# Window bounds between the first edge tiles, a ring of ten buffers, delayed early groups and halved base products in a graph network kernel

## The chip, the cores and the metric

The kernel runs on one core of one Trainium2 chip. The metric is the device time of one execution in microseconds, the median of several runs. The core has five engines, which run their own instruction queues in order and wait for each other by semaphores: TensorE (PE in the profile), VectorE (DVE), ScalarE (ACT), GpSimd (POOL) and SyncE (SP), which only issues DMA transfers here. POOL issues the indirect DMAs, the gathers.

## The reference

Four stages, each added to the residual x of 3125 nodes by 256 features. There are 50000 edges, sorted by destination.

```
x = x + gat(layernorm(x), [src, dst], direction, W_forward, W_reverse, attn)   # 4 heads of 64
x = x + ffn(layernorm(x))       # 6 experts, top 2, three products of 256x256 each
x = x + rgcn_two_layers(layernorm(x), [src, dst], edge_type, edge_weight)      # 8 bases, 16 types
x = x + routed_ffn(layernorm(x))                                               # 32 experts, argmax

gat:  messages = h_fwd[src] * dir[:, 0:1] + h_rev[src] * dir[:, 1:2]
      scores = leaky_relu(messages @ attn.T, 0.2); weights = softmax over the edges of a destination
      out[dst, head] += messages * weight[head]
rgcn: H = x @ (sum_b att[type, b] * basis[b]);  msg = H[src, type] * edge_weight
      agg = segment_sum(msg, dst) / count;  out = agg + x @ root + bias, then layer norm and relu
```

## The kernel before, in words

The edges are cut into ET = 391 tiles of 128. The kernel has these stages, one after the other.

**Tables (0 to about 70 us).** The nodes are normalized and multiplied with the two direction weights; the rows of 138 floats go to gat_table in DRAM. VectorE also reduces the destinations of each edge tile to their least and greatest node (tile_bounds), and SyncE writes these to DRAM and reads them back to all partitions (emm, semaphore bounds_back).

**Window bounds.** From them VectorE works out, in a list of some fifty small operations on up to 392 columns (lines 1422 to 1490), where each tile's window of nodes begins, which groups of tiles overlap, and whether the data fit the windows at all. Each is issued with steps.step, which waits for its end. It ends in two signals (windows_done) and in tables that the loops read.

**Edge loop of the first layer.** One slot i for each tile, and TAIL = 18 more. POOL gathers the 128 rows of tile i into gat_ring, which has U = 6 buffers (lines 655 to 658; a gather waits for m_used of the tile six before it). ACT copies the reverse half, scaled, into rev, six buffers (line 772); DVE combines it with the forward half to msg (line 1529, which signals m_used). Every fourth slot DVE builds one-hot rows for the degrees of the nodes (degrees, lines 1497 and 1499) and PE sums them up. GE = 14 tiles make a group, of which there are EG = 28. When the last tile of group g is through, its steps begin, each a fixed number of slots late: maximum of the scores (0, with PE at 1, DVE at 2, PE at 3), difference (4), exponential on ACT (5), then two visits a slot, each of one tile: DVE builds coefficients (late 6, line 1571), PE multiplies (late 7, line 1058). PE ends with a copy by ACT (late 15, line 784), a transposition (16), and ACT's raw_sums (late 17, lines 756 to 762), which SyncE stores to gat_sums. group_at(slot, late) and visits_at(slot, late) say which group is at which step in a slot. ACT's first raw_sums waits for pad_stored: SyncE has then filled gat_sums' padding, sorted_x and the four aggr tables with zeros, 20 MB in six transfers that it issues from 84 us on. Edge types and coefficients for the later layers (edge_types, edge_coefs) are made in chunks of 32 tiles every 16 slots, by chunk_at.

**Long way.** A loop over all tiles follows for data that don't fit the windows; with these data it goes round once, with one edge tile (lines 793 to 803 on ACT). ACT waits ahead of it until all group sums are stored. Then the sums come back from DRAM, and the experts' stage follows (about 640 to 1125 us).

**Two relational layers (about 1128 to 1685 and to 2250 us).** POOL gathers the 256-float rows of each tile into ring, RING = 14 buffers (line 700). DVE builds coefficients for 8 bases by 12 nodes (line 1777), up to CSL = 24 tiles ahead, PE multiplies (line 1258). HE = 7 tiles make a half group, two of them a pair. Behind the first half group of each pair PE runs the base products of the pair before (pair_product, products, line 1198: 8 bases by 2, 32 passes) into bank 4, in one go. ACT copies the result, SyncE adds it to the aggr tables and reads the tile's parts back, and DVE makes the layer's output of a node tile (tile_out, lines 1743 to 1770). DVE has tile_out in its order behind every second half group of coefficients. After the routed experts' blocks, the output is stored.

The order of each engine's work is written out by hand; nothing is scheduled by a planner.

## Time and profile before

| | |
|---|---|
| median of 3 runs | 2427.0 us (2421.72 to 2430.02) |
| the profiled execution | 2427.46 us, of which its span is 2425.6 us |
| PE busy | 1835.2 us, 76% of the span |
| DVE busy | 1084.8 us, 45% |
| ACT busy | 693.3 us, 29% |
| POOL busy | 1288.5 us, 53% |
| mean granted clock of PE | 0.841 of full speed |

The profile is of one execution. Busy time of an engine is the time in which an instruction of it ran; issuing a DMA from SP isn't counted, an indirect DMA on POOL is. Shares are averages over stages which have different limits, so a stage has to be read by itself. Of the time in which an engine was idle the profile says what ended it: an instruction of another engine, a DMA, or "issue", which is none that it shows.

### The profile page before, as it was taken

The numbers are of one execution on the slowest core, as the hardware profiler recorded it, in microseconds if no ns is written. First come the engines' busy times: TensorE is split into PE (matmuls) and PEld (weight loads), VectorE is DVE, ScalarE is ACT, GpSimd is POOL, SyncE is SP. The second block draws the span as 40 slices with busy tenths as digits, with TensorE's granted clock in tenths as the row PEclk, the third lists the DMA queues.
The fourth block names the chain that finished last, engine by engine and source line by source line (L and its number), as shares of the span: only waits on it lengthen the run. The fifth ranks groups of instructions, "written<-read, shape, count | busy, mean of one in ns | idle before, by whom it ended". The sixth has DMA issues, their size and how long they took to land.

```text
span 2425.6 us, 33455 instructions
## 1 busy us (share of the span) xinstructions
PE 1835.2 (76%) x9451; PEld 1450.5 (60%) x9451; DVE 1084.8 (45%) x3822; ACT 693.3 (29%) x1628; POOL 1288.5 (53%) x1329
## 2 busy tenths in 40 slices
PE   3146665555599999996988999996899998997272
PEld 3034443333376776774877787784778887885151
DVE  4456776666323333323243433433254545545243
ACT  2133333333233333332222222221332323322020
POOL 0367777777050000002777777772777777772424
PEclk9566675655699999998999899897999999998596
DMA  3762222222500000001444444443344444443455
GB/s 104 235 203 64 63 62 66 63 65 64 184 17 22 1 22 11 1 12 51 119 127 132 133 127 140 130 129 115 115 126 123 137 123 125 127 129 94 165 160 163
DMA packets 164673, 245.56 MB, mean 101 GB/s; under 512 B 32870, under 2 KB 130924, under 8 KB 164124
## 3 DMA queue, kind: packets, MB, share of 16 engines
q0 software_dynamic: 52544, 137.02, 20.9%
q1 hardware_dynamic: 111964, 106.44, 13.7%
q8 instruction: 92, 1.51, 0.3%
q14 instruction: 73, 0.60, 0.1%
HBM read 188.49 MB, written 54.85 MB: 100 GB/s over the span
## 4 chain that ended last, share of the span: by engine, by line
PE 47%; DMA 19%; POOL 13%; DVE 7%; issue 7%; ACT 3%; SPq 2%; DVEq 0%; POOLq 0%; ACTq 0%
PE bank L1198 16%; PE bank L1258 9%; DMA region_m<-h_table,src_idx 7%; POOL region_r L649 6%; POOL region_m L649 6%; DMA region_r<-gat_table,src_idx 5%; PE bank L1097 5%; PE bank L1128 5%; PE bank L1109 4%; SPq L451 2%; DMA region_b<-sorted_x 2%; PE bank L1244 1%; DMA aggr<-region_o 1%; DVE region_b L1497 1%; POOL sorted_x L707 1%
## 5 line engine op out<-in xcount | busy, mean ns | idle before, releaser
L649 POOL DMA_INDIRECT region_m<-h_table,src_idx x782 | 793.3, 1014 | 245.5 <-issue 175.2
L649 POOL DMA_INDIRECT region_r<-gat_table,src_idx x391 | 381.4, 975 | 224.1 <-issue 93.3
L1258 PE MATMUL bank<-region_b,region_m 128*128 128x96 f32 x3128 | 425.2, 289 | 85.2 <-DMA region_m<-h_table,src_idx 78.7
L1258 PEld LDWEIGHTS bank<-region_b,region_m 128*128 128x128 f32 x3128 | 393.9, 201 | 123.5 <-issue 121.9
L1198 PE MATMUL bank<-region_m 128*128 128x256 f32 x1856 | 456.0, 408 | 4.6 <-ACT region_m L887 4.6
L1198 PEld LDWEIGHTS bank<-region_m 128*128 128x128 f32 x1856 | 381.5, 209 | 63.1 <-issue 5.4
L1743 DVE TENSOR_TENSOR region_m<-region_m 128x256 f32<-128x256 f32 x50 | 21.5, 431 | 485.7 <-DMA region_m<-aggr 485.7
L772 ACT ACTIVATE region_b<-region_r,region_b 128x69 f32<-128x69 f32 x391 | 137.1, 353 | 332.5 <-DMA region_r<-gat_table,src_idx 332.2
L1058 PE MATMUL bank<-region_a,region_m 128*65 128x128 f32 x836 | 197.4, 391 | 38.6 <-DVE region_a L1571 31.5
L1777 DVE SCALAR_TENSOR_TENSOR region_b<-iota_n,rel_l,region_a 128x96 f32<-128x96 f32 x782 | 192.5, 312 | 75.6 <-PE bank L1258 61.0
L688 POOL COPY idx<-src_idx 128x1 int32 x2 | 1.1, 560 | 421.7 <-issue 421.7
L1058 PEld LDWEIGHTS bank<-region_a,region_m 128*65 128x65 f32 x836 | 134.1, 196 | 94.2 <-issue 63.6
L1529 DVE SCALAR_TENSOR_TENSOR region_m<-region_r,region_b 128x69 f32<-128x69 f32 x391 | 112.0, 288 | 172.0 <-ACT region_b L772 169.7
L919 ACT ACTIVATE region_m<-bank 128x512 f32<-128x512 f32 x224 | 121.0, 592 | 224.9 <-PE bank L1258 224.9
L1646 DVE SCALAR_TENSOR_TENSOR x_res<-bank,wsel,x_res 128x256 f32<-128x256 f32 x150 | 66.7, 480 | 211.8 <-PE bank L1128 211.8
L1030 PE MATMUL bank<-region_b 128*128 128x25 bf16 x391 | 27.4, 185 | 147.4 <-DVE region_b L1499 147.3
L863 ACT ACTIVATE bank<-zeros 128x512 f32<-128x512 bf16 x240 | 134.1, 593 | 7.6 <-POOLq L679 3.9
L1571 DVE SCALAR_TENSOR_TENSOR region_a<-iota_n,region_b,region_a 128x128 f32<-128x128 f32 x418 | 127.3, 344 | 1.3 <-ACT region_a L778 1.3
L1097 PE MATMUL bank<-region_m 128*128 128x320 f32 x400 | 122.0, 462 | 2.1 <-ACT region_m L819 2.1
L1030 PEld LDWEIGHTS bank<-region_b 128*128 128x128 bf16 x391 | 18.8, 105 | 170.7 <-DVE region_b L1499 169.9
L1109 PE MATMUL bank<-region_m 128*128 128x320 f32 x400 | 113.6, 434 | 2.8 <-ACT region_m L826 2.8
L1128 PE MATMUL bank<-region_m 128*128 128x256 f32 x500 | 112.0, 379 | 0.0
(290 smaller groups left out, 2111.0 us busy)
## 6 DMA issues: line engine op xcount, KB each, us to landing
aggr<-region_o SPq DMA_DIRECT2D x4, 3328.0 KB, 28.6
region_m<-aggr SPq DMA_DIRECT2D x100, 128.0 KB
region_m<-h_table,src_idx POOLq DMA_INDIRECT x782, 2.8
sorted_x<-region_o SPq DMA_DIRECT2D x1, 7168.0 KB, 22.9
aggr<-region_m SPq DMA_DIRECT2D x112, 64.0 KB
region_b<-sorted_x SPq DMA_DIRECT2D x56, 128.0 KB, 2.3
sorted_o<-region_a SPq DMA_DIRECT2D x56, 128.0 KB, 1.9
region_m<-h_table SPq DMA_DIRECT2D x50, 128.0 KB, 3.4
```

The source lines that it names most:

```text
L649: pool.indirect_dma_start(out=out, out_offset=None, in_=table, in_offset=bass.IndirectOffsetOnAxis(ap=at, axis=0)).then_inc(done, 16)
L772: act.activation(rev[:, j, :], gat_ring[:, j, C0:T0W], ACT.Copy, scale=dir_e[:, i, 1:2]).then_inc(g0_rev, 1)
L863: return act.activation(bank[i][:, :].rearrange("p (s n) -> p s n", s=2), zeros[:, :].unsqueeze(1).broadcast_to([P, 2, D]), ACT.Copy)
L919: last = act.activation(sT[q % 2][:, k, :, h % 2 * HN:(h % 2 + 1) * HN], bank[h % 2 * 2 + k][:, :].rearrange("p (b n) -> p b n", n=HN), AC ...
L1058: pe.matmul(sums_hn[:, :, 0:WN] if back else sums_hn[:, :, bass.ds(first, WN)], msg[:, e, 0:F + 1], coef[:, visit % CS, :].rearrange("p (h ...
L1097: last = pe.matmul(bank[nb][:, 0:HB], ew[e][0][:, k, m * P:(m + 1) * P], xT5[:, k, nb * HB:(nb + 1) * HB], start=(k == 0), stop=(k == 1))
L1109: last = pe.matmul(bank[2 + nb][:, 0:HB], ew[e][1][:, k, m * P:(m + 1) * P], h1T[:, e % 2, k, nb * HB:(nb + 1) * HB], start=(k == 0), stop ...
L1128: last = pe.matmul(o, h2T[:, e % 2, k, j * P:(j + 1) * P], ew[e][2][:, k, :], start=(k == 0), stop=(k == 1))
L1198: last = pe.matmul(out, q_sT[:, k, b, :], basis[l][:, b, k, :], start=(b == 0 and k == 0), stop=(b == B - 1 and k == 1))
L1258: last = pe.matmul(sums[:, :, bass.ds(first, WL)], ring[:, n % RING, k * P:(k + 1) * P], coefs[:, n % CSL, :, :], start=False, stop=False, ...
L1571: v.scalar_tensor_tensor(coef[:, visit % CS, :].rearrange("p (h n) -> p h n", h=HEADS), nodes, rel_b[:, g:g + 1] if back else rel_f[:, e:e ...
L1777: v.scalar_tensor_tensor(coefs[:, n % CSL, :, :], iota_n[:, 0:WL].unsqueeze(1).broadcast_to([P, B, WL]), rel_l[:, i:i + 1], coef_l[l][:, i ...
```

## The change

It has four parts.

1. The window-bounds operations on VectorE stay the same and in the same order, but the first 25 edge tiles (edge_tile, which holds what line 1529 did) stand between them, one after every two operations. PRE = 26 tiles are through before the loop of slots begins, and the chunks of edge types start 26 slots later. gat_ring gets GR = 10 buffers, six where they were and four in other regions; rev keeps six, so ACT now waits for m_used itself.
2. Groups 0 and 1 are due 14 and 7 slots later (due); visits_at allows two groups in one slot. The degrees start at slot 30 and come every third slot instead of every fourth (degrees_at).
3. ACT waits ahead of the long way for all stores of group sums but the last.
4. The base products of a pair are issued in two halves: bases 0 to 3 behind the fourth tile of the half group, 4 to 7 at its end. The last pair of a layer has both at once.

```diff
+GR = 10
+PRE = 26
...
+def due(g):
+    return last_tile(g) + (14, 7, 0)[min(g, 2)]
+
+
+def degrees_at(slot, late):
+    k, r = divmod(slot - late - PRE - 4, 3)
+    return k if r == 0 and 0 <= k < (ET + 3) // 4 else None
+
+
 def group_at(slot, late):
     for g in range(EG):
-        if last_tile(g) + late == slot:
+        if due(g) + late == slot:
             return g
     return None
 
 
 def visits_at(slot, late):
...
+    return [(g, n, i, back) for g in range(EG) for n, (i, back) in enumerate(visits_of(g))
+            if due(g) + late + n // 2 == slot]
...
-        gat_ring = region_r[:, 0:U * T0W].rearrange("p (j c) -> p j c", c=T0W)
+        gat_ring = [region_r[:, j * T0W:(j + 1) * T0W] for j in range(6)] + [
+            x[:, at + j * T0W:at + (j + 1) * T0W] for x, at in ((region_b, 2784), (region_o, 674)) for j in range(2)]
...
         def chunk_at(i, offset):
-            c, r = divmod(i - offset, CA)
+            c, r = divmod(i - offset - PRE, CA)
...
             for i in range(ET):
-                if i >= U:
-                    pool.wait_ge(m_used, i - U + 1)
-                gather(gat_ring[:, i % U, :], gat_table, src_idx[:, i:i + 1], got[i % U])
+                if i >= GR:
+                    pool.wait_ge(m_used, i - GR + 1)
+                gather(gat_ring[i % GR], gat_table, src_idx[:, i:i + 1], got[i % GR])
...
-                    act.wait_ge(got[j], (i // U + 1) * 16)
-                    act.activation(rev[:, j, :], gat_ring[:, j, C0:T0W], ACT.Copy,
+                    act.wait_ge(got[i % GR], (i // GR + 1) * 16)
+                    if i >= U:
+                        act.wait_ge(m_used, i - U + 1)
+                    act.activation(rev[:, j, :], gat_ring[i % GR][:, C0:T0W], ACT.Copy,
...
-            act.wait_ge(s_stored, 16 * EG)
+            act.wait_ge(s_stored, 16 * (EG - 1))
...
-                def pair_product(q):
+                def pair_product(q, parts=(0, 1)):
                     p = l * EG + q
-                    pe.wait_ge(e_copied, 2 * p + 2)
-                    if p >= 1:
-                        pe.wait_ge(e_out, p)
-                    products(sT[q % 2], bank[4][:, 0:D]).then_inc(e_product, 1)
+                    if parts[0] == 0:
+                        pe.wait_ge(e_copied, 2 * p + 2)
+                        if p >= 1:
+                            pe.wait_ge(e_out, p)
+                    for part in parts:
+                        last = products(sT[q % 2], bank[4][:, 0:D], range(part * B // 2, (part + 1) * B // 2))
+                    if parts[-1] == 1:
+                        last.then_inc(e_product, 1)
...
                         last.then_inc(e_used, 1)
+                        if h % 2 == 0 and h >= 2 and i == half_group(h)[HE // 2]:
+                            pair_product(q - 1, (0,))
                     if h % 2 == 0 and h >= 2:
-                        pair_product(q - 1)
+                        pair_product(q - 1, (1,))
...
+            def edge_tile(i):
+                v.wait_ge(g0_rev, i + 1)
+                v.scalar_tensor_tensor(msg[:, i, :], gat_ring[i % GR][:, 0:C0], dir_e[:, i, 0:1], rev[:, i % U, :],
+                                       ALU.mult, ALU.add).then_inc(m_used, 1)
+
             steps.step(v.tensor_copy(emm[:, :, ET:ET + 1], emm[:, :, ET - 1:ET]))
             steps.step(v.tensor_copy(halves[:, 1:EH], by_group(lo_e, HE)[:, 1:EH, 0]))
+            edge_tile(0)
             steps.step(v.memset(halves[:, 0:1], 0.0))
...
+            edge_tile(24)
             steps.step(v.scalar_tensor_tensor(lane_f, tile_f, -float(P), dst_f[:, 0:ET], ALU.mult, ALU.add))
+            for i in range(25, PRE):
+                edge_tile(i)
...
-                    if i % 4 == 3 or i == ET - 1:
-                        degrees(i // 4)
+                    edge_tile(i)
+                if degrees_at(i, 0) is not None:
+                    degrees(degrees_at(i, 0))
```

## Rows read from the trace of the kernel before

**Rows 1.** Busy time by window: start:end, length, each engine (instructions), clock, DMA share, GB/s.
```profile
core 0: us, PE busy (x) PEld busy (x) DVE busy (x) ACT busy (x) POOL busy (x), PEclk, DMA share, GB/s
86.00:102.00 16.00, 0.00 (x0) 0.00 (x0) 14.41 (x47) 0.00 (x0) 0.00 (x0) 0.50 1.04 348
...
102.00:143.00 41.00, 14.63 (x90) 10.61 (x90) 21.25 (x78) 11.84 (x30) 29.08 (x31) 0.58 1.06 365
...
153.00:608.00 455.00, 269.02 (x1454) 180.39 (x1454) 309.94 (x1160) 158.18 (x496) 345.92 (x354) 0.63 0.26 63
...
1128.00:1655.00 527.00, 473.54 (x2577) 403.67 (x2578) 191.47 (x658) 145.21 (x299) 401.03 (x392) 0.91 0.44 127
```

**Rows 2.** Groups of instructions on POOL: busy us, mean ns, idle before by releaser.
```profile
L649 POOL DMA_INDIRECT region_m<-h_table,src_idx x782 | 793.3, 1014 | 245.5 <-issue 175.2 <-PE bank L1258 70.4
L649 POOL DMA_INDIRECT region_r<-gat_table,src_idx x391 | 381.4, 975 | 224.1 <-issue 93.3 <-DMA gat_table<-region_b 68.0 <-DVE region_m L1529 62.8
```

**Rows 3.** Timeline of POOL: start us, us, instruction [idle before, releaser].
```profile
70.17 1.10 POOL L649 DMA_INDIRECT region_r<-gat_table,src_idx  x1 [68.00 <-DMA gat_table<-region_b]
...
102.63 0.95 POOL L649 DMA_INDIRECT region_r<-gat_table,src_idx  x1 [25.13 <-DVE region_m L1529]
...
153.60 1.15 POOL L649 DMA_INDIRECT region_r<-gat_table,src_idx  x1 [10.06 <-DVE region_m L1529]
...
606.68 0.95 POOL L649 DMA_INDIRECT region_r<-gat_table,src_idx  x1 [0.30 <-issue]
```

**Rows 4.** Chain of work that ended last, 76 to 156 us: start us, us, what.
```profile
124.40 27.74 DMA aggr<-region_o
```

**Rows 5.** Timeline of ACT, 68 to 176 us.
```profile
109.16 0.35 ACT L772 ACTIVATE region_b<-region_r,region_b 128x69 f32<-128x69 f32 x1 [5.14 <-DMA region_r<-gat_table,src_idx]
...
152.22 0.38 ACT L756 ACTIVATE region_o<-bank 128x256 f32<-128x256 f32 x1 [10.89 <-DMA aggr<-region_o]
```

**Rows 6.** Timeline of DVE: first bounds operation and the first behind them.
```profile
81.44 0.17 DVE L1422 COPY region_b<-region_b 128x2 f32<-128x2 f32 x1 [15.84 <-DMA region_b<-bounds]
...
101.06 0.37 DVE L1518 CAST region_m<-region_m 128x396 f32<-128x396 int32 x1
```

**Rows 7.** Timelines of DVE and ACT at the end of the edge loop.
```profile
610.15 0.55 DVE L1497 TENSOR_TENSOR region_b<-iota_n,region_b 128x384 bf16<-128x384 f32 x1
...
610.79 0.20 DVE L1539 SCALAR_TENSOR_TENSOR region_m<-region_m 128x52 f32<-128x52 f32 x1
...
614.90 3.76 DVE L1571 SCALAR_TENSOR_TENSOR region_a<-iota_n,region_b,region_a 128x128 f32<-128x128 f32 x14 [1.34 <-ACT region_a L778]
...
623.18 0.16 DVE L1590 TENSOR_TENSOR region_a<-region_m,glr 128x4 f32<-128x4 f32 x1 [1.82 <-PEq L427]
...
625.05 0.21 ACT L798 ACTIVATE region_a<-region_a 128x4 f32<-128x4 f32 x1 [2.34 <-DMA gat_sums<-region_o]
```

**Rows 8.** End of layer 0: last gather, a gather's landing (DMA issues), PE's timeline.
```profile
1650.76 0.95 POOL L649 DMA_INDIRECT region_m<-h_table,src_idx  x1 [0.30 <-issue]
...
region_m<-h_table,src_idx POOLq DMA_INDIRECT x782, 2.8
...
1646.87 8.97 PE L1198 MATMUL bank<-region_m 128*128 128x256 f32 x32
...
1655.90 2.82 PE L1258 MATMUL bank<-region_b,region_m 128*128 128x96 f32 x24
```

**Rows 9.** End of layer 1: last gather, and PE's timeline.
```profile
2205.05 0.94 POOL L649 DMA_INDIRECT region_m<-h_table,src_idx  x1 [0.30 <-issue]
...
2201.27 7.10 PE L1198 MATMUL bank<-region_m 128*128 128x256 f32 x32
...
2208.65 2.82 PE L1258 MATMUL bank<-region_b,region_m 128*128 128x96 f32 x24
```

**Rows 10.** A burst on DVE and the gather beside it, layer 0.
```profile
1204.82 3.29 DVE L1777 SCALAR_TENSOR_TENSOR region_b<-iota_n,rel_l,region_a 128x96 f32<-128x96 f32 x14
...
1206.95 1.98 POOL L649 DMA_INDIRECT region_m<-h_table,src_idx  x1 [0.30 <-issue]
```

More of the change, by code:

```diff
@@ L87, in visits_at @@
 def visits_at(slot, late):
-    for g in range(EG):
-        n = 2 * (slot - late - last_tile(g))
-        if 0 <= n < GE + 1:
-            return [(g, m, i, back) for m, (i, back) in enumerate(visits_of(g)) if n <= m < n + 2]
-    return []
+    return [(g, n, i, back) for g in range(EG) for n, (i, back) in enumerate(visits_of(g))
+            if due(g) + late + n // 2 == slot]
 def tiles_after(g):
@@ L1025, in _ @@
                     last.then_inc(c_product, 1)
-                if i % 4 == 0 and 1 <= i // 4 <= (ET + 3) // 4:
-                    k = i // 4 - 1
+                k = degrees_at(i, 1)
+                if k is not None:
                     pe.wait_ge(deg_in, k + 1)
@@ L1193, in layer, with products @@
                 tiles, edges = long_way(pe)
-                def products(q_sT, out):
-                    for b in range(B):
+                def products(q_sT, out, part=range(B)):
+                    for b in part:
                         for k in range(2):
@@ L1520, in _ @@
             group_m = gmx[0:HEADS, 0:1]
-            for i in range(ET + TAIL):
-                j = i % U
+            for i in range(PRE, ET + TAIL):
                 if chunk_at(i, 12) is not None:
```

41 lines of the change are left out of this document (31 added, 10 removed).

## Prediction

> **What bounds the kernel now.** I read the page first (where each engine is busy), then the windows cut at the stage borders, then the idle times of the two gather lines, then the timelines at the places where those lines stop. The windows say that the kernel is a chain of stages with different limits [rows 1]. The edge loop of the first layer (153 to 608 us) has PE busy 269 of 455 us, DVE 310, POOL 346; the node loop of a relational layer (1128 to 1655) has PE 474 of 527 and POOL 401. The decision is in POOL's idle time. An indirect gather shows some 0.94 us and is followed by 0.30 us before the next even if nothing is awaited, so one takes about 1.25 us. For the 782 gathers of the two relational layers the idle time is 245.5 us [rows 2]; 782 x 0.30 is 234.6, and the two starts explain the rest. POOL never waits for a free ring buffer there: the releaser "PE bank L1258" has 70.4 us over 231 gathers, 0.30 each. Both layers run at the pace of the gathers, and PE waits for them in spite of its high share.
>
> The edge loop has the same pace but two real holes [rows 3]: 25.1 us (77.5 to 102.6), when the six ring buffers are full and VectorE is at the bounds of the windows, and 10.1 us (143.5 to 153.6). From 153.60 to the end of the last gather at 607.63 there is no hole: 354 gathers in 454.0 us, 1.283 each. The second hole is ScalarE's: its queue is in order, and at slot 30 (tile 13, late 17) it waits for pad_stored, the zeroing of the DRAM tables. The fill ends at 124.40 + 27.74 = 152.1 us [rows 4], and ACT goes on at 152.22 after 10.9 us of idle time [rows 5]. Behind it stand the rev copies of tiles 31 on, so gather 37 (which needs tile 31) is blocked: 37 gathers are out when the fill ends. The first hole is thus partly covered by the second: what counts is how many gathers are out when the fill ends, and when that is.
>
> **Part 1: interleaved bounds and ten buffers.** The same VectorE operations run, in another order. They take 19.6 us from 81.44 to 101.06 [rows 6]. Ten gathers leave from 70.17 on without a wait, until about 82.7; tile 0 is through VectorE at about 82.2, after two bounds operations, so the eleventh leaves at about 82.7 and the hole of 25.1 us is closed at this place. A tile costs DVE 0.2 to 0.29 us, so 25 of them make the stretch some 6 us longer: about 1.03 us per pair of bounds operations and a tile, under the gather's 1.25. Under the fill a gather takes longer to arrive: issued at 102.63, copied by ACT at 109.16 [rows 3, 5], 6.5 us, and through DVE a us later; ten buffers cover 12.5 us, so POOL doesn't stop. windows_done comes some 6 us later, near 107; its first users on PE are at slot 34, near 120, and don't come to it before. The new wait of ACT for m_used (the rev ring keeps six buffers) is met as long as DVE is within six tiles of ACT; it is one behind. I cost it at zero; were that cover gone, it would cost a DVE backlog, bounded by rival C.
>
> **Part 2: early groups delayed.** Group 0 is due 14 slots later, so ACT comes to pad_stored at slot 44. Tile 44 is then through, tile 45 is not, and gather 55 is the first that is blocked. Gather 54 can leave at 82.7 + 44 x 1.283 = 139 us, well ahead of the fill's end. So 55 gathers are out instead of 37: 18 x 1.283 = 23.1 us ahead. Of these 14 are from the delay and 4 from the ring; without the delay, the closed hole of 25 us would give only the 4, or 5 us.
>
> The fill is later because more gathers run beside it. Without gathers (86 to 102) DMA moved 348 GB/s; with 31 of them in 41 us 365 GB/s [rows 1], of which the gathers (128 x 552 bytes, 70.7 KB) are 53, so the fill had 312. Some 13 gathers more beside it: by these rates 16 us x 36 GB/s is 0.58 MB, 1.7 us; by the DMA share of the edge loop (0.26 x 1.283 = 0.33 us each) 4.3 us. Below zero is excluded, as the fill moves the same bytes. I take 2.5, between them. Net 20.6 us.
>
> After the resume, slots 33 to 54 carry the visits of groups 0 to 2 without a gap. Two visits of 0.27 (14 in 3.76 us [rows 7]), a tile of 0.2 to 0.3, a third of a degrees group (0.8) and the groups' own steps make up some 1.2 us of DVE per slot, just under the pace. Ten full buffers absorb that. Later, degrees come every third slot instead of every fourth: DVE goes from 310/354 = 0.88 us per tile to about 0.94 until slot 321 and less after it, against 1.283. Hidden by the gather. The types and coefficients move by 26 slots with their PE and ACT steps; they are not needed before the relational layer, 500 us later.
>
> **Part 3: the end of the edge loop.** The last group's maximum waited for the last degrees (610.15 to 610.79): 0.6 us, now gone. ACT's wait for all stores becomes one for all but the last: it stood 2.34 us for the DMA and left at 625.05, while VectorE's input, begun at 623.18, was there at 623.34 [rows 7]. It is next, so 1.5 us are gained. The last store itself lands at 625, before the long way's store at 631.8.
>
> **Part 4: base products in halves.** The same 32 passes, 3.5 us after the fourth tile and 3.5 at the half group's end. In the body this is worth nothing: PE's 7 us stop is absorbed by 14 buffers (17.5 us) already, and POOL doesn't wait. It counts where the gathers end. In layer 0 the last gather leaves at 1650.76 and lands at 1650.76 + 0.95 + 2.8 = 1654.5, but PE is in the product until 1655.8 and through the last six tiles at 1658.7 [rows 8]. In halves, the fourth tile of half group 54 comes three gathers before 1646.9, at 1643.1; the first half ends near 1647.2, three tiles at 0.47 follow, and the second half is done at about 1652.1. PE has caught up before the last landing and is through its last tile near 1655.3: 3.4 us; I take 3.3. In layer 1 the last gather lands at 2208.8 and PE ends its tiles at 2211.5 [rows 9]; it would be 2209.3: 2.1 us. The last product, the store, the read back and the last two tiles follow and move with it. Bounds 0 and 7 us for both together, 7 being two halves of 3.5.
>
> **Sum**: 20.6 + 0.6 + 1.5 + 3.3 + 2.1 = 28.1 us. The profiled execution took 2427.46 us (its span is 2425.6, 1.9 us lie around it): 2399.4. The median of the runs is 0.5 lower, 2427.0: 2398.9, so 2399. The experts' stage and the routed blocks are untouched and move as a whole.
>
> **A price that the rows leave open.** In the relational layers the gathers show 1014 ns on average, not 945, which makes 55 us. The long ones lie in bursts of VectorE: a burst of 14 coefficient operations from 1204.82 to 1208.11, and a gather begun at 1206.95 that took 1.98 us, ending 0.8 us behind it [rows 10]. The burst follows each tile_out. With halves the product ends some 3.5 us earlier, and so does tile_out, at about 16 us behind the half group's last tile; the last coefficient of the burst is free after some 14.5, so the burst remains whole. I leave the 55 us as they are.
>
> The Trainium skill ("SBUF — State Buffer", Who interferes with whom) says that copies, casts and tensor_scalar in a two-port mode lock GpSimd out of writing descriptors, while tensor_tensor with two SBUF inputs doesn't. The burst above, of two-input operations, speaks against its second half. Its first half speaks against this change, which puts such operations beside gathers for the first time; rival B is that case, and by it the sum falls only beyond 16 us of lost time.
>
> **Rivals.**
> A2, the halves change the bursts for the better: if tile_out came 3 us earlier still, coefficients would come one by one, and up to half of the 55 us would go: 2399 - 27 = 2372, more likely part of it, 2380. Against it: the 14.5 to 16 us above.
> B, gathers are held by the interleaved bounds operations: these stood alone on DVE before. Should they hold POOL for their whole 19.6 us and DVE's tiles for 6 more, 25 us, the 16 us between gather 54 (139) and the fill's end (154.6) hide the first 16; 9 are lost: 2408. It decides from 16 us on. For it: the held gather of rows 10. Against it: bounds operations wait for each other, bursts don't.
> C, VectorE bounds the loop after the resume (1.2 us of work per slot, no gap in 22 slots): 22 x 0.4 = 9 us, 2408; with the fill 4.3 us late too, 2410.
> D, the change doesn't do what it says: ACT or PE stands for the fill before slot 44 by another way. Only the ring's 4 gathers remain, and Parts 3 and 4: 5 + 7.5 less the fill's delay, 2417; without the halves' gain 2422.
> E, slower: the same bursts in the relational layers, moved so that each of the 50 holds a gather, and for longer, as the PE rhythm changes. Now 55 us over 782 gathers. It takes 28 + 7 = 35 us more, a mean of 1059 ns instead of 1014, to be slower by 0.3%. All 50 held by 1.7 us would give 85, 30 more: 2429. Only bursts as long as layer 0's first would pass the point; say 2440.
>
> **How the numbers follow.** Forecast (2388 to 2407) 0.72; A2 0.06; B 0.06; C 0.06; D 0.05; E 0.05, of which 0.03 beyond the bound. B and C lie inside the range up to 2413, D and E and A2 outside: 0.16 are left out. The range is 2388 to 2413: the low end is a fill without delay and 7 us for the halves plus some of A2. Faster by over 0.3% (7.3 us, about what a measurement of this kernel tells from no change) 0.92, within 0.05, slower 0.03.
>
> **What the profile of the changed kernel would show.** POOL without a hole at 77 to 102, and one of 14 to 17 us before gather 55, ending at 156 to 157, 1.5 us behind the fill (Part 2; if it ends elsewhere or 55 isn't the number, D). Last gather of the edge loop ending near 587, not 607.6. ACT L798 without a wait for a DMA. POOL idle in the layers still 0.30 per gather, busy mean near 1.01 us (A2 below 0.98, E over 1.05). PE ending the last tiles less than a us behind the last landing. Wrong would make me a held POOL between 82 and 108 by over 16 us, DVE idle-free after the resume, or another mean of the layers' gathers.

## The result and the profile after

The changed kernel takes 2399.1 us, the median of 7 runs (2391.34 to 2412.06); the kernel before took 2421.7 in 7 runs beside them (2418.83 to 2430.02). The ratio is 0.9907, 95% interval 0.9881 to 0.9932. Forecast were 2399.0 us and a gain of 28.1 us. The gain is 22.6 us between the medians and 25.4 between the spans of the profiled executions (2425.6 and 2400.2). That the time itself fits to a tenth is luck: the three runs from which the sum started lay 5.3 us above the median of all seven, and the gain was put 5.5 too high.

GpSimd's timeline after, to be read beside [rows 3] and the POOL lines of [rows 8, 9]:

```profile
69.26 1.10 POOL L658 DMA_INDIRECT region_r<-gat_table,src_idx  x1 [67.09 <-DMA gat_table<-region_b]
...
81.91 1.12 POOL L658 DMA_INDIRECT region_r<-gat_table,src_idx  x1 [0.30 <-issue]
...
153.63 1.15 POOL L658 DMA_INDIRECT region_r<-gat_table,src_idx  x1 [12.37 <-DVE region_m L1441]
...
588.05 1.01 POOL L658 DMA_INDIRECT region_r<-gat_table,src_idx  x1 [0.30 <-DVE region_m L1441]
...
1629.05 0.95 POOL L658 DMA_INDIRECT region_m<-h_table,src_idx  x1 [0.30 <-issue]
...
2182.64 0.95 POOL L658 DMA_INDIRECT region_m<-h_table,src_idx  x1 [0.31 <-issue]
```

The eleventh gather leaves at 81.91 without a wait, so the hole of 25.1 us is gone. One hole is left, 12.37 us in front of the gather with index 55, and it ends as before behind the fill. The last gather of the edge loop ends at 589.06, not 607.63. ScalarE's timeline names the fill as the cause, and shows that the long way no longer waits for a store (compare [rows 5] and the last line of [rows 7]):

```profile
152.25 0.39 ACT L765 ACTIVATE region_o<-bank 128x256 f32<-128x256 f32 x1 [17.93 <-DMA aggr<-region_o]
...
604.65 0.20 ACT L809 ACTIVATE region_a<-region_a 128x4 f32<-128x4 f32 x1 [1.25 <-DVE region_a L1637]
```

Windows after (the columns are those of [rows 1]). In 86 to 102 us 13 gathers now run beside the bounds operations, 0.95 us each on average, and DMA moves 370 GB/s instead of 348. In the edge loop POOL is busy 333 of 436 us; the next to last line is the start of the experts' stage, of which more below.

```profile
core 0: us, PE busy (x) PEld busy (x) DVE busy (x) ACT busy (x) POOL busy (x), PEclk, DMA share, GB/s
86.00:102.00 16.00, 0.00 (x0) 0.00 (x0) 13.19 (x48) 3.53 (x10) 12.35 (x13) 0.50 1.06 370
102.00:143.00 41.00, 17.23 (x97) 13.00 (x97) 25.42 (x98) 11.22 (x29) 30.42 (x30) 0.62 1.07 370
...
153.00:589.00 436.00, 267.02 (x1449) 178.83 (x1449) 305.32 (x1136) 151.54 (x481) 332.86 (x336) 0.62 0.26 63
...
640.00:670.00 30.00, 26.61 (x76) 17.24 (x76) 10.14 (x34) 9.52 (x19) 19.19 (x19) 0.75 0.36 115
...
1116.00:1633.00 517.00, 459.05 (x2607) 391.79 (x2608) 192.48 (x658) 146.97 (x301) 390.45 (x392) 0.94 0.45 130
```

PE at the end of layer 0, beside [rows 8]. The two halves stand apart (16 passes each), and the last tiles end at 1633.1. The last gather, which leaves at 1629.05, has then just landed (0.95 + 2.8 to 3.1 us). In this execution the tail behind that landing is gone:

```profile
1621.78 3.65 PE L1209 MATMUL bank<-region_m 128*128 128x256 f32 x16
1625.27 1.47 PE L1273 MATMUL bank<-region_b,region_m 128*128 128x96 f32 x12
1626.58 3.65 PE L1209 MATMUL bank<-region_m 128*128 128x256 f32 x16
1630.06 0.38 PE L1250 MATMUL bank<-ident,region_m 128*128 128x128 f32 x2
1630.28 2.82 PE L1273 MATMUL bank<-region_b,region_m 128*128 128x96 f32 x24
1634.68 7.07 PE L1209 MATMUL bank<-region_m 128*128 128x256 f32 x32
```

The groups on GpSimd, beside [rows 2]. In the relational layers idle time is again 0.30 us per gather, and a gather shows 1005 ns instead of 1014:

```profile
L658 POOL DMA_INDIRECT region_m<-h_table,src_idx x782 | 785.8, 1005 | 246.3 <-issue 169.0 <-PE bank L1273 77.3
```

From these timelines come the differences by stage, in us, after less before; they add up, but for rounding, to the 25.4 of the spans:

| stage | before | after | difference |
|---|---|---|---|
| start to the first gather | 70.2 | 69.3 | -0.9 |
| first gather to the end of the edge loop's last | 537.5 | 519.8 | -17.7 |
| from there to layer 0's first gather | 525.3 | 531.6 | +6.3 |
| gathers of layer 0 | 518.8 | 509.3 | -9.5 |
| layer 0's last to layer 1's first | 42.2 | 38.4 | -3.8 |
| gathers of layer 1 | 512.1 | 515.2 | +3.1 |
| layer 1's last to the end | 219.6 | 216.6 | -3.0 |

Two of these the sum of the prediction doesn't have: 6.4 us less in the gathers of the two layers, and 8.0 us more in the stretch up to layer 0 (the 6.3 of the table and the 1.7 that Part 3 gives there, see below). That they nearly cancel is luck as well.

### The profile page after: what moved, and what is told of

It is laid out like the page before. It is cut to its first block, busy times and chain, and to the rows that moved or that the text cites. A ratio compares the mean times of both kernels' runs of the same rounds, so it can differ in the third digit from the quotient of the medians.

```text
span 2400.2 us, 33865 instructions
## 1 busy us (share of the span) xinstructions
PE 1824.1 (76%) x9451; PEld 1436.7 (60%) x9451; DVE 1086.8 (45%) x3822; ACT 694.0 (29%) x1628; POOL 1288.1 (54%) x1329
## 4 chain that ended last, share of the span: by engine, by line
PE 48%; DMA 19%; POOL 14%; issue 7%; DVE 6%; ACT 3%; SPq 3%; DVEq 0%; POOLq 0%; ACTq 0%
PE bank L1209 15%; PE bank L1273 10%; DMA region_m<-h_table,src_idx 10%; PE bank L1108 6%; PE bank L1139 5%; POOL region_r L658 5%; POOL region_m L658 5%; PE bank L1120 4%; SPq L460 3%; DMA region_r<-gat_table,src_idx 2%; DMA region_b<-sorted_x 2%; POOL region_b L658 2%; POOL region_o L658 2%; DMA aggr<-region_o 1%; POOL sorted_x L716 1%
## 5 line engine op out<-in xcount | busy, mean ns | idle before, releaser
L658 POOL DMA_INDIRECT region_m<-h_table,src_idx x782 | 785.8, 1005 | 246.3 <-issue 169.0
L1209 PE MATMUL bank<-region_m 128*128 128x256 f32 x1856 | 450.0, 399 | 4.6 <-ACT region_m L898 4.6
L1209 PEld LDWEIGHTS bank<-region_m 128*128 128x128 f32 x1856 | 364.4, 201 | 55.9 <-issue 5.3
L658 POOL DMA_INDIRECT region_r<-gat_table,src_idx x235 | 233.1, 992 | 150.4 <-DMA gat_table<-region_b 67.1
L697 POOL COPY idx<-src_idx 128x1 int32 x2 | 1.1, 564 | 429.2 <-issue 429.2
L783 ACT ACTIVATE region_b<-region_r,region_b 128x69 f32<-128x69 f32 x235 | 81.6, 352 | 192.6 <-DMA region_r<-gat_table,src_idx 190.9
L830 ACT ACTIVATE region_m<-bank,eb 128x320 f32<-128x320 f32 x120 | 62.7, 526 | 170.8 <-PE bank L1108 170.8
L1139 PE MATMUL bank<-region_m 128*128 128x256 f32 x500 | 112.0, 379 | 0.0
L1441 DVE SCALAR_TENSOR_TENSOR region_m<-region_r,region_b 128x69 f32<-128x69 f32 x235 | 67.8, 289 | 94.2 <-ACT region_b L783 92.2
## 6 DMA issues: line engine op xcount, KB each, us to landing
sorted_x<-region_o SPq DMA_DIRECT2D x1, 7168.0 KB, 25.4
```

The source lines that it names most:

```text
L658: pool.indirect_dma_start(out=out, out_offset=None, in_=table, in_offset=bass.IndirectOffsetOnAxis(ap=at, axis=0)).then_inc(done, 16)
L783: act.activation(rev[:, j, :], gat_ring[i % GR][:, C0:T0W], ACT.Copy, scale=dir_e[:, i, 1:2]).then_inc(g0_rev, 1)
L1139: last = pe.matmul(o, h2T[:, e % 2, k, j * P:(j + 1) * P], ew[e][2][:, k, :], start=(k == 0), stop=(k == 1))
L1209: last = pe.matmul(out, q_sT[:, k, b, :], basis[l][:, b, k, :], start=(b == 0 and k == 0), stop=(b == B - 1 and k == 1))
```

## The experiments

The table gives for each kernel the ratio to the kernel before with its 95% interval, and from its trace the length of the edge loop (first gather to the end of the last), the holes, and the time from the loop's end to layer 0's first gather.

| kernel | median us | ratio | edge loop | holes, before gather | to layer 0 |
|---|---|---|---|---|---|
| before | 2421.7 | 1 | 537.5 | 25.1 (6), 10.1 (37) | 525.3 |
| after | 2399.1 | 0.9907 (0.9881 to 0.9932) | 519.8 | 12.4 (55) | 531.6 |
| e1 ring alone | 2422.4 | 0.9990 (0.9976 to 1.0004) | 530.9 | 19.8 (10), 11.7 (41) | 528.8 |
| e2 delay alone | 2420.1 | 0.9989 (0.9972 to 1.0007) | 525.5 | 24.4 (6) | 525.2 |
| e3 no interleaving | 2403.9 | 0.9933 (0.9907 to 0.9959) | 519.2 | 19.8 (10) | 522.5 |
| e4 halves alone | 2419.1 | 0.9980 (0.9962 to 0.9999) | 535.3 | 24.6 (6), 9.3 (37) | 527.0 |
| e5 after again | 2403.0 | 0.9928 (0.9902 to 0.9953) | 520.3 | 11.9 (55) | 529.5 |
| e6 own zeros | 2386.7 | 0.9865 (0.9839 to 0.9890) | 505.6 | none | 522.1 |
| e7 delay 28 | 2393.3 | 0.9890 (0.9867 to 0.9914) | 508.6 | none | 523.1 |
| e8 ring of 6 | 2410.4 | 0.9935 (0.9903 to 0.9966) | 523.0 | 4.5 (6), 13.1 (51) | 527.5 |
| e9 third alone | 2408.2 | 0.9933 (0.9911 to 0.9954) | 522.7 | 19.8 (10) | 522.3 |
| e10 no degrees | 2374.7 | 0.9797 (0.9766 to 0.9828) | 495.6 | none | 521.3 |
| e11 spread degrees | 2385.6 | 0.9839 (0.9794 to 0.9885) | 507.0 | none | 522.6 |
| e12 third and chunks | 2403.4 | 0.9925 (0.9897 to 0.9953) | 523.7 | 19.2 (10) | 521.0 |

**e1, the ring alone.** The kernel before with ten gather buffers:

```diff
-                if i >= U:
-                    pool.wait_ge(m_used, i - U + 1)
+                if i >= GR:
+                    pool.wait_ge(m_used, i - GR + 1)
```

> The kernel before with ten gather buffers alone (no interleaving, no delay, no halves). My theory, that the number of gathers out when the zero fill ends sets the edge loop: ACT still comes to the fill at slot 30, 41 gathers are out instead of 37, the hole ahead of gather 41 ends near 153.6, and the last gather ends 4 x 1.283 = 5 us earlier, near 602.5. Rival, that the first hole (25 us) is what costs: ten buffers take 5 us of that hole as well, and the same 5 us come out, so the hole's place tells the two apart: gather 41 under my theory. Rival that the ring covers DMA latency in the steady loop: per gather clearly under 1.28 us. Whole time 2417 to 2422 against 2422 to 2427.

Timeline of GpSimd:

```profile
101.86 0.95 POOL L651 DMA_INDIRECT region_r<-gat_table,src_idx  x1 [19.84 <-DVE region_m L1533]
...
152.45 1.15 POOL L651 DMA_INDIRECT region_r<-gat_table,src_idx  x1 [11.66 <-DVE region_m L1533]
...
599.57 1.05 POOL L651 DMA_INDIRECT region_r<-gat_table,src_idx  x1 [0.30 <-issue]
```

The first hole is 5.3 us shorter, and the second now stands before gather 41, four gathers later: the loop is 6.5 us shorter. The whole time shows no clear gain (0.9990, up to 1.0004).

**e2, the delay alone.** The kernel before with due(g) = last_tile(g) + (14, 7, 0)[min(g, 2)] in group_at and visits_at, and nothing else.

> The kernel before with groups 0 and 1 due 14 and 7 slots later, and nothing else. My theory: POOL starts again at 102.6 with six gathers out and reaches the fill's end (152.2) with about 45 out, before ACT comes to slot 44, so there is no second hole at all, and the last gather ends near 102.6 + 385 x 1.283 = 596.6, 11 us earlier than before. Rival, that each slot of delay gives 1.28 us whatever else: 14 slots, 18 us. Rival that the delay only moves the wait: 0.

```profile
103.91 0.95 POOL L650 DMA_INDIRECT region_r<-gat_table,src_idx  x1 [24.37 <-DVE region_m L1530]
...
134.16 1.15 POOL L650 DMA_INDIRECT region_r<-gat_table,src_idx  x1 [1.01 <-DVE region_m L1530]
...
596.75 0.95 POOL L650 DMA_INDIRECT region_r<-gat_table,src_idx  x1 [0.30 <-issue]
```

The first hole stays, the second is gone, the loop is 12.0 us shorter. The median again shows less than the loop (0.9989, up to 1.0007). The runs of one kernel spread over 10 to 23 us here, but that alone doesn't explain it: the intervals allow at most 5.8 us for e1 and 6.8 us for e2, less than the 6.5 and 12.0 us of their loops. Each trace is one execution (e2's was 2413.2 us, 7 below its median). What e1 and e2 gain in the loop can be read in their traces; why their whole times don't show all of it is open.

**e3, all but the interleaving.** Ring, delay, shorter wait and halves; bounds operations in a block, degrees every fourth slot, chunks from slot 0, as before.

> All parts of the change but the interleaving (and with it the degrees at every fourth slot and the edge types from slot 0, as before): ten buffers, delayed groups, the shorter wait for the stores, halves. My theory: after VectorE's bounds the gathers run from 102.6 on, gather 10 first, and never meet the fill, so the last ends near 102.6 + 381 x 1.283 = 591.4, only 2 to 3 us behind the full change's 589.1; whole time within 4 us of it. Rival, that the interleaving is the main part (it removes the 25 us hole): 15 to 20 us slower than the full change, near 2417.

```profile
102.26 0.95 POOL L652 DMA_INDIRECT region_r<-gat_table,src_idx  x1 [19.84 <-DVE region_m L1540]
...
588.32 0.94 POOL L652 DMA_INDIRECT region_r<-gat_table,src_idx  x1 [0.31 <-issue]
```

The loop takes 519.2 us against 519.8 of the full change. Ring and delay make the whole gain of the edge loop, and interleaving adds nothing: with it the fill stops POOL for 12.4 us, without it the bounds do for 19.8 us and the fill doesn't. Starts of single gathers, in us from the first gather, tell where the lead goes:

| gather | 55 | 218 | 320 | 390 |
|---|---|---|---|---|
| before | 108.5 | 317.5 | 447.7 | 536.5 |
| e3 | 91.0 | 299.7 | 429.2 | 518.2 |
| after | 84.4 | 300.0 | 431.1 | 518.8 |

At gather 55 the full change is 6.6 us ahead of e3; by gather 218 that is lost. e9 to e12 look for the reason.

**e4, the halves alone.** The kernel before with the halved pair_product.

> The kernel before with the base products in halves alone. My theory: nothing in the body of the layers (POOL idle still 0.30 us per gather), 3.8 us from the last gather of layer 0 to the first of layer 1 (42.2 before) and 3.0 us behind the last gather of layer 1; whole time 5 to 7 us less, 2415 to 2421. Rival, that the halves make VectorE's bursts beside the gathers shorter: the gathers' excess over 0.945 us (31 and 24 us in the two layers before) falls in both layers by more than 5 us. The full change had 20 and 27, which doesn't decide.

From layer 0's last gather to layer 1's first it takes 38.0 us instead of 42.2, and from layer 1's last to the end 216.2 instead of 219.6: 4.2 and 3.4 us. The two layers' gathers take 1029.3 us together against 1030.9, with 29.5 and 24.0 us above 0.945 per gather (before 31.1 and 24.4). So in this execution the halves are worth 7.6 us at the ends and nothing that can be seen in the body. The section on the prediction shows that the size at the ends changes from one execution to the next.

**e5, the changed kernel once more**, unedited, to see what repeats.

> The changed kernel as it is, as a control for the stages beside the next three on one chip. The stage borders should repeat within 1 us for the hole and the last gather of the edge loop (589), and by up to 10 us in the two relational layers and the experts' stage, if these are where the spread of the runs (2391 to 2412) comes from. Rival: the spread comes from the edge loop.

The edge loop repeats within 0.5 us (520.3, hole of 11.91 before gather 55). The layers don't: 514.1 and 509.5 us of gathers against 509.3 and 515.2, that is 5 us up and 6 us down, though together they repeat (1023.6 against 1024.5).

**e6, a zero source of its own.** In the changed kernel ACT waits for the fill because it writes its sums where the fill reads its zeros. Here the fill reads another tile:

```diff
+        pad_zeros = sb("pad_zeros", [P, 1, SUM_W])
...
-            load(gat_sums[N:N + P, :], g_out[:, 0, :], pad_stored)
+            load(gat_sums[N:N + P, :], pad_zeros[:, 0, 0:SUM_W], pad_stored)
...
-                    act.wait_ge(pad_stored, 6 * 16)
```

> The changed kernel with a zero tile of its own as the source of the fill, so that ACT's first raw_sums no longer has to wait for the fill. My theory: the hole of 12.4 us ahead of gather 55 is gone; the next thing late is the second wait for a store at slot 58 (at most 5 us on ACT, covered by the ring). The last gather of the edge loop ends 10 to 12 us earlier, 577 to 579, and the whole time is 10 to 12 us less than the changed kernel's. Rival, the fill's bandwidth is the bound and not the wait: gathers beside the fill lengthen, the hole turns into many short ones, and less than 4 us are gained.

Timeline of ACT, the chain that ended last, timeline of POOL, and two windows:

```profile
159.02 0.38 ACT L766 ACTIVATE region_o<-bank 128x256 f32<-128x256 f32 x1 [5.33 <-DMA gat_sums<-region_o]
```

```profile
126.11 29.10 DMA aggr<-pad_zeros
```

```profile
573.95 0.94 POOL L659 DMA_INDIRECT region_r<-gat_table,src_idx  x1 [0.30 <-issue]
```

```profile
143.00:153.00 10.00, 6.77 (x57) 4.81 (x55) 6.78 (x25) 3.26 (x12) 7.58 (x8) 0.83 0.97 333
...
626.00:656.00 30.00, 28.75 (x107) 20.22 (x106) 7.80 (x36) 11.81 (x24) 20.08 (x19) 0.94 0.33 107
```

The last hole is gone, and the loop takes 505.6 us, 14.2 less than the full change. Eight gathers now run in 143 to 153 us, where none did. The fill ends at 155.2 instead of 152.2, and POOL never stands for it. SyncE still waits for it before it stores the first sums, so ACT's third group stands 5.33 us for a store at 159.0, which the ten buffers cover. The median is 2386.7 us, 16.3 below the changed kernel (e5) in the same comparison; of the versions that compute everything only e11, which is built on this one, is as fast (2385.6). Here the interleaving seems to pay. e3 had no wait for the fill to be rid of, only the 19.8 us hole at the bounds; so most of the 13.6 us between the loops of e3 and e6 should be the interleaving's (e3 with a zero source of its own was not run).

**e7, a longer delay.** due(g) = last_tile(g) + (28, 21, 14, 7, 0)[min(g, 4)].

> The changed kernel with the first four groups due 28, 21, 14 and 7 slots later instead of the first two 14 and 7. ACT comes to the fill at slot 58, when about 69 gathers would be out, near 157 us. My theory: the hole is gone and the last gather ends 10 to 12 us earlier, as with the zero tile of its own. Rival, VectorE or PE bounds the packed visits (43 slots without a gap now): gathers from 155 to 200 us go at more than 1.35 us each, and a part is given back, 5 us or less gained.

```profile
579.45 0.97 POOL L658 DMA_INDIRECT region_r<-gat_table,src_idx  x1 [0.30 <-DVE region_m L1441]
```

No hole either, but the loop takes 508.6 us, 3.0 more than in e6: from gather 60 to 218 one takes 1.335 us against 1.314. To put off more groups hides the fill too, and fills the slots behind it with two groups' visits for longer. The sign of the rival shows: from 155 to 200 us gathers start 1.48 us apart, against 1.36 in the full change. The price stays small all the same: the loop is 11.2 us shorter than the full change's.

**e8, the full change with six buffers** (GR = 6).

> The changed kernel with a ring of six buffers again. My theory: 51 gathers out at the fill's end instead of 55, so the last gather of the edge loop ends 5 us later, near 594, and the hole ends at gather 51. If six buffers (7.5 us) don't cover the latency beside the fill (6.5 us and VectorE's turn), there are short holes between 85 and 140 us, which the wait for the fill hides. Rival, the ten buffers matter in the steady loop too: more than 1.31 us per gather and over 8 us in all.

```profile
82.03 1.18 POOL L658 DMA_INDIRECT region_r<-gat_table,src_idx  x1 [4.52 <-DVE region_m L1441]
...
154.27 1.15 POOL L658 DMA_INDIRECT region_r<-gat_table,src_idx  x1 [13.12 <-DVE region_m L1441]
```

With a ring of six the fill blocks gather 51 instead of 55, so four gathers are indeed the ring's share. They cost 3.2 us of loop (523.0 against 519.8) where 4 x 1.283 = 5.1 had been the estimate. From gather 60 to 218 this kernel is 2.2 us faster than the full change, though degrees and chunks are the same.

**e9, degrees every third slot alone.** e3 with the degrees in slots 3, 6, 9 and so on.

```diff
+def degrees_at(slot, late):
+    k, r = divmod(slot - late - 3, 3)
+    return k if r == 0 and 0 <= k < (ET + 3) // 4 else None
```

> The version without the interleaving (e3) with one thing changed: the degrees every third slot from slot 3 on, instead of every fourth. In the full change a gather of slots 60 to 320 took 1.302 us against 1.274 in e3, and 1.252 behind the last degrees against 1.274. My theory: VectorE's operations of the degrees hold gathers, more so when they come closer: about 1.29 to 1.30 us in slots 60 to 290 and 1.25 behind them, the edge loop's end 2 to 5 us later than e3's 589.3. Rival, that it is the later start of the edge-type chunks (26 slots) or the packed visits: 1.274 as in e3.

The loop is 3.5 us longer than e3's. In slots 60 to 290 a gather takes 1.290 us, behind slot 325 1.254, as the theory has it. From gather 60 to 218 the loop takes 204.2 us against 201.7.

**e10, no degree sums.** e6 without VectorE's and PE's degree steps (98 of them); each node counts as having one edge, so the output isn't the reference's.

> The version with a zero tile of its own (e6), with the degree sums left out altogether: neither VectorE's one-hot rows nor PE's products for them run, and each node counts as having one edge. It shows what the degrees cost the gathers. My theory: 1.25 to 1.26 us per gather in slots 60 to 390 (1.297 and 1.252 in e6), the edge loop's end 8 to 13 us before e6's 574.9. Rival, that other operations hold the gathers: still 1.28 or more, under 5 us.

```profile
565.06 0.94 POOL L659 DMA_INDIRECT region_r<-gat_table,src_idx  x1 [0.30 <-issue]
```

The loop takes 495.6 us, 10.0 less than e6: 0.10 us for each degree step, though VectorE has gaps and POOL waits for nobody. The cost is in the gathers themselves: from gather 60 to 320 one takes 1.268 us instead of 1.297, and from 60 to 390 1.264, a little over the 1.25 to 1.26 expected. VectorE's operations and PE's sums went together, so the run doesn't say which of the two holds the gathers.

**e11, the degrees spread over the loop.** e6 with a step every 3.65 slots up to slot 384 instead of every third up to 321.

> The version with a zero tile of its own (e6), with the 98 degree steps spread over slots 30 to 384 (every 3.65 slots) instead of slots 30 to 321. If the cost of a degree step grows with its density (0.10 us at every fourth slot, 0.15 at every third, by the slots of e3 and e6), the edge loop ends 3 to 5 us before e6's 574.9, and the gathers of slots 60 to 390 take 1.275 to 1.285 throughout. Rival, a step costs the same wherever it stands: the end stays within 1 us of e6's.

The loop takes 507.0 us, 1.4 more than e6 and not less. The theory that density is the price missed; the rival, the same price wherever a step stands, had the end within 1 us. The whole time isn't longer (2385.6 us, and the interval overlaps e6's). What VectorE is relieved of in the first part it does in the last: from gather 325 to 390 one takes 1.273 us instead of 1.252.

**e12, third slot and later chunks.** e9 with chunk_at also 26 slots later.

```diff
-            c, r = divmod(i - offset, CA)
+            c, r = divmod(i - offset - 26, CA)
```

> The version without the interleaving and with the degrees every third slot (e9), with the chunks of edge types starting 26 slots later, as in the full change. In slots 60 to 320 a gather took 1.302 to 1.303 us in the full change, 1.286 in e9 and 1.274 in e3. My theory: the later chunks are the rest, because they now meet denser stretches of VectorE's list: 1.298 to 1.305 us here. Rival, that the interleaving leaves the engines in another phase to each other, whatever the chunks do: 1.286 as in e9. In the time of the whole kernel this is 4 us at most, inside its spread.

Over slots 60 to 320 a gather takes 1.292 us, against 1.286 of e9 and the 1.302 of the full change: between the two theories. It is clearer where the loss lies, in the slots of the chunks. From gather 60 to 218:

| kernel | before | e3 | e9 | e12 | e6 | e5 | after | e8 |
|---|---|---|---|---|---|---|---|---|
| us for 158 gathers | 202.6 | 201.7 | 204.2 | 206.3 | 207.6 | 207.7 | 207.5 | 205.3 |

Of the 5.8 us between e3 and the full change, e9's edit brings 2.5, the chunks' later start 2.1 more, and 1.2 stay open. The full change repeats this stretch within 0.2 us (e5). But the ring of six alone moves it by 2.2 us (e8), as much as either edit. So the shares show what each edit did here, and not that its operations are what holds the gathers.

## Why the prediction was right, and where not

**The mechanism of the fill held.** What counts is the number of gathers out when the fill ends: 37 before, 41 with the ring (e1), 51 with interleaving and delay but six buffers (e8), 55 with all: the prediction's 14 of the delay and 4 of the ring. The first hole is gone, and the second stands where it was forecast. Part 2's net 20.6 us came out as 17.7 us of loop, or 18.6 with the 0.9 us by which the first gather came earlier, which is none of the change's.

**The mis-sized term is the 1.283 us per gather behind the resume.** It was taken over from the trace of before; 336 gathers now took (589.06 - 153.63)/336 = 1.296, which is 4.4 us more. The prediction checked VectorE's load there (0.94 us per tile against 1.283) and called the denser steps hidden. VectorE's queue was indeed short enough, but single gathers ran longer beside it. Timelines of POOL and of DVE in the changed kernel:

```profile
206.88 0.94 POOL L658 DMA_INDIRECT region_r<-gat_table,src_idx  x1 [0.30 <-issue]
208.13 1.48 POOL L658 DMA_INDIRECT region_r<-gat_table,src_idx  x1 [0.30 <-issue]
```

```profile
206.65 0.61 DVE L1618 SCALAR_TENSOR_TENSOR region_a<-iota_n,region_b,region_a 128x128 f32<-128x128 f32 x2
207.17 0.28 DVE L1441 SCALAR_TENSOR_TENSOR region_m<-region_r,region_b 128x69 f32<-128x69 f32 x1
207.37 0.61 DVE L1618 SCALAR_TENSOR_TENSOR region_a<-iota_n,region_b,region_a 128x128 f32<-128x128 f32 x2
207.90 0.29 DVE L1441 SCALAR_TENSOR_TENSOR region_m<-region_r,region_b 128x69 f32<-128x69 f32 x1
208.10 0.61 DVE L1618 SCALAR_TENSOR_TENSOR region_a<-iota_n,region_b,region_a 128x128 f32<-128x128 f32 x2
208.62 0.29 DVE L1441 SCALAR_TENSOR_TENSOR region_m<-region_r,region_b 128x69 f32<-128x69 f32 x1
208.84 0.68 DVE L1546 TENSOR_TENSOR region_b<-iota_n,region_b 128x512 bf16<-128x512 f32 x1
209.44 0.25 DVE L1548 TENSOR_TENSOR region_b<-iota_n,region_b 128x100 bf16<-128x100 f32 x1
```

VectorE works without a gap here. The gather at 206.88 took 0.94 us in spite of that, and the one at 208.13 took 1.48; which operation holds one the rows don't tell. In slots 60 to 320 gathers of over 1.05 us number 27 before, 17 in e3 and 40 after. The change puts more VectorE work into slots 55 to 218: degrees, and the chunks that stood partly in front of the fill's end. e10 shows that the degree steps carry such a price (10.0 us for 98, PE's sums for them included); e12 points to the chunks' place. Whether every third slot costs more than every fourth is not settled: e9 says 3.5 us of loop, e11 says that spreading gives nothing back.

**The fill was delayed less than taken.** I had taken 2.5 us, between 1.7 and 4.3. In the chain of the changed kernel that ended last, the end of the fill is

```profile
126.14 26.03 DMA aggr<-region_o
```

It ended at 152.17 instead of 152.14 [rows 4], with 12 more gathers beside it (43 leave between 84 and 152 us, 31 before), and gather 55 left at 153.63, not at 156 to 157. Part of this is an earlier start: SyncE issues the fill's first transfer at 83.64 instead of 84.25. From there the fill took 0.6 us longer, and 1.6 in e5. DMA moved 370 GB/s in 86 to 102 us and 370 in 102 to 143, where [rows 1] have 348 and 365. Less the gathers' bytes that leaves the fill, by my estimate, 313 GB/s in the first window, as the low bound had it, and 318 instead of 312 in the second, which gives back a part. In e6, with gathers up to its end, the fill took 3.9 us longer than in the kernel before. The two errors, 2.5 us too dear and 4.4 too cheap, offset each other in part.

**Interleaving: right to give it nothing, and not for its own sake.** Part 1 closed the hole, Part 2 gave the change only the ring's and the delay's gathers. e3 confirms it by experiment, and e6 shows the condition: with the fill's wait removed the same interleaving stands behind a loop of 505.6 us. The prediction didn't ask whether the wait itself is needed; it is there only since sums and zeros share a tile.

**Rival B did not happen.** Gathers beside the bounds operations took 0.95 us on average (13 in 12.35 us, the first window). Of the 21 that leave between 80 and 107 us the two longest took 1.24 and 1.29, and all were held by 1 us together, where the rival needed 16. The prediction had weighed a rule of the Trainium skill ("SBUF — State Buffer", Who interferes with whom) by which copies and casts lock GpSimd out; among the bounds operations are such by name (the trace doesn't say in which mode they ran), and in this chain, where each waits for the one before and the longest takes 0.59 us, no gather was held by more than 0.35 us. The second half, that two SBUF inputs leave the writing of descriptors alone, is given in the Trainium skill as an inference, for tensor_tensor. A burst of scalar_tensor_tensor in layer 1 holds a gather again:

```profile
1674.68 5.59 DVE L1824 SCALAR_TENSOR_TENSOR region_b<-iota_n,rel_l,region_a 128x96 f32<-128x96 f32 x24
```

```profile
1677.27 3.83 POOL L658 DMA_INDIRECT region_m<-h_table,src_idx  x1 [0.30 <-issue]
```

That speaks against the inference. It need not speak against the rest of that section of the Trainium skill, which also has an operation with two SBUF inputs contend with a GpSimd instruction that reads SBUF; a gather's row numbers (src_idx) lie there. No run here tells the two apart. The two gathers that left earlier in the same burst, at 1674.68 and 1675.93, took 0.94 and 1.04 us.

**Rivals C, D and E.** VectorE did not bound the loop: it was busy 305 of 436 us, and POOL shows no wait beyond its 0.30 us after gather 56. ACT stood for the fill at slot 44 and not before, so D did not happen. The bursts in the layers did not grow (1005 ns).

**Part 3** gave 1.7 of 2.1 us. VectorE's rows after:

```profile
591.62 0.20 DVE L1586 SCALAR_TENSOR_TENSOR region_m<-region_m 128x52 f32<-128x52 f32 x1
...
603.89 0.16 DVE L1637 TENSOR_TENSOR region_a<-region_m,glr 128x4 f32<-128x4 f32 x1 [1.70 <-PEq L436]
```

The last maximum begins at 591.62, 2.56 us behind the last gather's end instead of 3.16 [rows 3, 7]: 0.6 us, as forecast. VectorE's product, begun at 603.89, is taken up by ACT at 604.65, 0.76 us later instead of 1.87: 1.1, where 1.5 was forecast, because ACT still takes 0.6 us from the input's end.

**Part 4** gave 3.8 and 3.0 us in the profiled execution and 4.2 and 3.4 in e4, where 3.3 and 2.1 were forecast, but only 2.1 and 1.6 in e5, the same kernel again. Over all profiles the two stretches take 38.8 and 218.1 us on average with halves (eleven) and 41.7 and 219.5 without (before, e1, e2): 2.9 and 1.3. The mechanism is the forecast one, a stop of PE half as long ahead of the last tiles. The size depends on the clock at that moment. The product of the kernel before [rows 8] took 8.97 us at a granted clock of 0.79, and e1's took 7.10; in the changed kernel both halves ran at 1.00, in e5 the first ran at 0.67:

```profile
1625.15 5.33 PE L1209 MATMUL bank<-region_m 128*128 128x256 f32 x16
...
1631.63 3.65 PE L1209 MATMUL bank<-region_m 128*128 128x256 f32 x16
```

PE was through the last tiles of layer 0 7.0 us behind the last gather's end in before, 5.6 in e1, 3.1 in the changed kernel and 4.6 in e5. So the prediction, which set two halves of 3.5 us against the 8.97, put a slow moment of the clock down to the split. The halves do go with a higher clock of the whole kernel: its mean is 0.8475 in the ten runs of e4 against 0.8397 in the 25 of before beside them, and every version with halves has 0.846 or more, those without 0.840. Why was not tried. A2, shorter bursts, isn't shown: the layers' gathers take 1030.9, 1032.6 and 1026.3 us in before, e1 and e2, and 1021.2 to 1032.1 (mean 1027.5) in the eleven kernels with halves. The 6.4 us by which the profiled execution after is better there come back in e5, e6 and e7 (1021.2 to 1024.4), but not in e3, e4 and e9, which have the halves too (1029.3 to 1032.1). So they are neither chance alone nor the halves'; their cause is open.

**The experts' stage did not move as a whole.** From the edge loop's end to layer 0 the profiled execution took 6.3 us more, in spite of the 1.7 us of Part 3. The first ten matmuls of line 1153 behind the loop show what differs, in the changed kernel and in e6, which has the same code in this stage:

```profile
637.51 2.30 PE L1153 MATMUL bank<-rw,region_m 128*128 128x6 f32 x10 [0.62 <-ACT region_m L842]
```

```profile
622.08 1.28 PE L1153 MATMUL bank<-rw,region_m 128*128 128x6 f32 x10 [0.62 <-ACT region_m L842]
```

In the 30 us window from 51 us behind the loop's end the granted clock is 0.75 (window 640 to 670 above), between the two levels of 1.2 and 2.4 GHz, and 0.94 in e6 (window 626 to 656). Over all profiles a low number there goes with a long stage, if kernels with and without Part 3 are kept apart (loop's end to layer 0, us):

| granted clock in that window | without Part 3 | with Part 3 |
|---|---|---|
| 0.94 | before, e2: 525.2 to 525.3 | e3, e6, e7, e9 to e12: 521.0 to 523.1 |
| 0.89 | e1, e4: 527.0 to 528.8 | |
| 0.75 to 0.80 | | after, e5, e8: 527.5 to 531.6 |

A loss of 0.19 of the clock over 30 us is 5.7 us, and the 13 us ahead of the window (0.50 instead of 0.70) make 2.6 more; by this estimate 8.3 of the 9.5 us between the changed kernel and e6 are the clock's. The code of the stage is not the cause, and what in the work ahead of it decides when the clock rises was not tried. In the profiled execution it took back some 8 us of what the sum had forecast; how often that happens in the other runs isn't shown.

## What to carry to other kernels

When one engine's queue stands for a transfer, ask first why it must: here a tile shared by the transfer's source and a later output cost 14 us of the loop, while closing an earlier stall in front of the same wait moved nothing. A stall that precedes another is worth only the work that gets past the second one; count that work in items (37, 41, 51, 55 gathers), which can be checked in the trace before anything is timed. And work "hidden" in an engine's gaps still has a price where the engine that sets the pace runs longer beside it: take that from a run with the work left out.

## What the runs showed of the hardware

- An indirect gather of 128 rows shows 0.94 us, beside chained bounds operations of VectorE 0.94 to 1.29, up to 1.48 us in a stretch of the edge loop where VectorE had no gap, and 3.83 us beside a run of 24 two-input operations (5.59 us long); it ends 0.8 us behind that run.
- 98 degree steps, two operations of VectorE and PE's sums each, cost the gather loop 10.0 us, though POOL waits for neither: 0.10 us a step.
- A fill of DRAM moved 348 GB/s alone; with 13 gathers beside it in 16 us DMA moved 370 GB/s. With 12 more gathers beside it the whole fill took 0.6 and 1.6 us longer (changed kernel and e5), with gathers up to its end 3.9 us (e6).
- The granted clock at the start of the experts' stage was 0.75 to 0.94 over 30 us in kernels with the same code there. The same ten matmuls took 2.30 or 1.28 us, and the stage some 8 us more by the estimate above; the repeat of the changed kernel (0.80) stayed low as well.
- The same 32 passes of the base product took 8.97 us at a granted clock of 0.79 (before) and 7.10 in e1, where PE was through the last tiles of the layer 1.4 us earlier.
